# Splines: one more block in flight, tile loads ahead of stores, statistics on ScalarE, and the first spline's leaky ReLU on ScalarE and GpSimd

## The edit

- The edges' steps from `rows` to `reduction` run one block later against the gathers (`product` lag 2 instead of 1, `rows`, `spread`, `columns` lag 1 instead of 0), and each engine's list has a new order. States go straight into the kept array HS; the copy through `hs` is gone.
- The node tiles have a ring of four load buffers, and the store of a tile is issued behind the load of a later one.
- The statistics (a sum and a sum of squares) come from two ScalarE activations with an accumulated output in place of VectorE's batch statistics.
- In spline 1 the leaky ReLU is made of Relu(0.99 z) and 0.01 z on ScalarE, and GpSimd adds the two and the tile in two additions.
- The weights of the three splines are loaded and reordered during layer 0. Some scratch arrays move into others that are free at that time.

```diff
             def weights(i, k, j):
+                if i == 4:
+                    for l in range(3):
+                        for k2 in range(KS):
+                            e.dma_start(g["Wk"][32 * k2:32 * k2 + 32, l], g["a"][f"W{l + 1}"][16 * k2:16 * k2 + 16].rearrange("k c o -> c k o")).then_inc(s["ws"], 16)
...
+            def spline_weights(i, k, j):
+                if i == BLOCKS // 2:
+                    e.wait_ge(s["ws"], 16 * 3 * KS)
+                    for l in range(3):
+                        e.copy(g["Wl"][:, l], g["Wk"][:, l].rearrange("p k f -> p f k"))
...
@@ -1064,19 +1077,24 @@
     a, V, BD, sb, psum, ident = g["a"], g["V"], g["BD"], g["sb"], g["psum"], g["ident"]
     HS, MSG, basis = g["HS"], g["MSG"], g["basis"]
     with ExitStack() as c:
-        s = sems(c, nc, f"sp{l}", "w wp " + GATHER + " yi0 yi1 yo0 yo1 ex ev lk ey hs hsd t1 t4 cf tt ttc y prod red m mw "
+        s = sems(c, nc, f"sp{l}", GATHER + " yi0 yi1 yi2 yi3 yo0 yo1 ex ev lk ey hs zs t1 t4 cf tt ttc y prod red m mw "
                  "zh zr zv zl zy st ag")
         px, pt = psum(c, "px", [P, P]), psum(c, "ptm", [P, P])
         ptt = psum(c, "ptt", [P, Q, P])
         py = [psum(c, f"py{n}", [P, BANK]) for n in range(3)]
         bank = (0, 1, 2, 1)
         pm, pz = psum(c, "pm", [P, P]), psum(c, "pz", [P, NB])
-        Wk, Wl = sb(c, "Wk", [P, 16, F]), sb(c, "Wl", [P, F, 16])
-        gx = sb(c, "gx", [P, 2, Q, F])
-        v, lk, hs = sb(c, "v", [P, P]), sb(c, "lk", [P, P]), sb(c, "hs", [P, P])
+        Wl = g["Wl"][:, l - 1]
+        if l > 1:
+            gx, v, lk = sb(c, "gx", [P, 2, Q, F]), sb(c, "v", [P, P]), sb(c, "lk", [P, P])
+        if l == 1:
+            seen, zs = sb(c, "seen", [P, 2, NB], BF16), g["early"][:, 0:2 * NB].rearrange("p (k c) -> p k c", k=2)
+        else:
+            seen = g["early"][:, 0:NB].bitcast(BF16).rearrange("p (k c) -> p k c", k=2)
+        parts = sb(c, "parts", [P, 2])
         T4, cf = sb(c, "T4", [P, Q, KS, F]), sb(c, "cf", [P, 2, Q, KS, KS])
         TT, prod, msg = sb(c, "TT", [P, 2, Q, P]), sb(c, "prod", [P, 2, F, 16]), sb(c, "msg", [P, Q, F])
-        yz, zv = sb(c, "yz", [P, 2, NB]), sb(c, "zv", [P, 2, NB])
+        yz, zv = sb(c, "yz", [P, RING, NB]), sb(c, "zv", [P, 2, NB])
         A, C = V[f"a{l - 1}"], V[f"c{l - 1}"]
         block = c.enter_context(nc.Block())
 
@@ -1086,35 +1104,34 @@
                 gather(e, s, k, i, g["ptrI"], g["runs"][0], gx, s["ex"])
 
             def dense(i, k, j):
-                after(e, s["zl"] if l < 3 else s["zv"], i + 1)
-                e.tensor_tensor(zv[:, k], zv[:, k], yz[:, k], ALU.add).then_inc(s["zy"], 1)
+                after(e, s["zl"] if l == 2 else s["zv"], i + 1)
+                if l == 1:
+                    e.tensor_tensor(zs[:, k], zs[:, k], yz[:, i % RING], ALU.add).then_inc(s["zl"], 1)
+                    e.wait_ge(s["zl"], i + 1)
+                    e.tensor_tensor(zv[:, k], zv[:, k], zs[:, k], ALU.add).then_inc(s["zy"], 1)
+                    return
+                e.tensor_tensor(zv[:, k], zv[:, k], yz[:, i % RING], ALU.add).then_inc(s["zy"], 1)
             staged(e, *([(0, sources)] if l > 1 else []), (1, dense))
 
         @block.sync
         def _(e):
-            Ws = a[f"W{l}"]
-            for k2 in range(KS):
-                e.dma_start(Wk[32 * k2:32 * k2 + 32], Ws[16 * k2:16 * k2 + 16].rearrange("k c o -> c k o")).then_inc(s["w"], 16)
-
             def load(i, k, j):
-                after(e, s["zy"], i - 1)
-                e.dma_start(yz[:, k], g["yf"][bass.ds(i + (l - 1) * BLOCKS, 1)].rearrange("b p c -> (b p) c")).then_inc(s[f"yi{k}"], 16)
+                after(e, s["zy"], i - RING + 1)
+                e.dma_start(yz[:, i % RING], g["yf"][bass.ds(i + (l - 1) * BLOCKS, 1)].rearrange("b p c -> (b p) c")).then_inc(s[f"yi{i % RING}"], 16)
 
             def store(i, k, j):
                 after(e, s["zy"], i + 1)
                 e.dma_start(g["yf"][bass.ds(i + l * BLOCKS, 1)].rearrange("b p c -> (b p) c"), zv[:, k]).then_inc(s[f"yo{k}"], 16)
-            staged(e, (0, load), (1, store))
+            staged(e, (0, load), (RING, store))
             for k in range(2):
                 e.wait_ge(s[f"yo{k}"], 16 * (BLOCKS // 2))
 
         @block.tensor
         def _(e):
-            e.wait_ge(s["wp"], 1)
-
             def dense(i, k, j):
                 after(e, s["zh"], i + 1)
                 after(e, s["zv"], i)
-                e.matmul(pz[:, :], BD[f"R{l}"], yz[:, k], start=True, stop=True).then_inc(s["zr"], 1)
+                e.matmul(pz[:, :], BD[f"R{l}"], yz[:, i % RING], start=True, stop=True).then_inc(s["zr"], 1)
 
             def sources(i, k, j):
                 after(e, s[f"got{k}"], 64 * j)
@@ -1123,9 +1140,10 @@
                 e.matmul(px[:, :], gx[:, k, :, :], ident, start=False, stop=True).then_inc(s["ex"], 1)
 
             def rows(i, k, j):
-                after(e, s["hs"], i + 1)
+                if l > 1:
+                    after(e, s["hs"], i + 1)
                 after(e, s["t4"], i)
-                e.transpose(pt[:, :], hs[:, :], ident).then_inc(s["t1"], 1)
+                e.transpose(pt[:, :], at(HS, i), ident).then_inc(s["t1"], 1)
 
             def columns(i, k, j):
                 after(e, s["t4"], i + 1)
@@ -1147,18 +1165,18 @@
                 after(e, s["red"], Q * (i + 1))
                 after(e, s["mw"], i)
                 e.transpose(pm[:, :], msg[:, :, :], ident).then_inc(s["m"], 1)
-            tile = [(1, product(q)) for q in range(Q)]
-            staged(e, tile[0], (2, messages), *([(0, sources)] if l > 1 else []), tile[1], tile[2], (0, rows), tile[3], (0, columns),
-                   (0, dense))
+            tile = [(2, product(q)) for q in range(Q)]
+            staged(e, (1, rows), tile[0], (1, columns), tile[1], (3, messages), *([(0, sources)] if l > 1 else []), tile[2], (0, dense), tile[3])
 
         @block.scalar
         def _(e):
-            e.wait_ge(s["w"], 64)
-            e.copy(Wl[:, :, :], Wk[:, :, :].rearrange("p k f -> p f k")).then_inc(s["wp"], 1)
+            e.activation(parts[:, 0:1], V[f"b{l}"], ACT.Identity, scale=SLOPE).then_inc(s["zs"], 1)
+            e.activation(parts[:, 1:2], V[f"b{l}"], ACT.Identity, scale=1.0 - SLOPE).then_inc(s["zs"], 1)
+            e.wait_ge(s["zs"], 2)
 
             def norm(i, k, j):
-                after(e, s[f"yi{k}"], 16 * j)
-                e.activation(yz[:, k], yz[:, k], ACT.Identity, bias=C, scale=A).then_inc(s["zh"], 1)
+                e.wait_ge(s[f"yi{i % RING}"], 16 * (i // RING + 1))
+                e.activation(yz[:, i % RING], yz[:, i % RING], ACT.Identity, bias=C, scale=A).then_inc(s["zh"], 1)
 
             def layer(i, k, j):
                 after(e, s["ex"], i + 1)
@@ -1167,9 +1185,7 @@
 
             def states(i, k, j):
                 after(e, s["ey"], i + 1)
-                after(e, s["t1"], i)
-                after(e, s["hsd"], i)
-                e.activation(hs[:, :], lk[:, :], ACT.Identity, bias=C, scale=A).then_inc(s["hs"], 1)
+                e.activation(at(HS, i), lk[:, :], ACT.Identity, bias=C, scale=A).then_inc(s["hs"], 1)
 
             def columns(i, k, j):
                 after(e, s["tt"], i + 1)
@@ -1180,8 +1196,20 @@
                 after(e, s["zr"], i + 1)
                 after(e, s["st"], i - 1)
                 after(e, s[f"yo{k}"], 16 * (j - 1))
-                e.activation(zv[:, k], pz[:, :], ACT.Identity, bias=V[f"b{l}"]).then_inc(s["zv"], 1)
-            staged(e, *([(1, layer), (1, states)] if l > 1 else []), (1, columns), (0, norm), (1, dense))
+                if l == 1:
+                    after(e, s["zy"], i - 1)
+                    e.activation(zs[:, k], pz[:, :], ACT.Relu, bias=parts[:, 1:2], scale=1.0 - SLOPE)
+                    e.activation(zv[:, k], pz[:, :], ACT.Identity, bias=parts[:, 0:1], scale=SLOPE).then_inc(s["zv"], 1)
+                else:
+                    e.activation(zv[:, k], pz[:, :], ACT.Identity, bias=V[f"b{l}"]).then_inc(s["zv"], 1)
+
+            def statistics(i, k, j):
+                after(e, s["zy"], i + 1)
+                after(e, s["st"], i)
+                e.activation(seen[:, 0], zv[:, k], ACT.Identity, accum_out=g["stats"][:, i, 0:1])
+                e.activation(seen[:, 1], zv[:, k], ACT.Square, accum_out=g["stats"][:, i, 1:2]).then_inc(s["st"], 1)
+
+            staged(e, (1, dense), (1, columns), *([(0, layer), (0, states)] if l > 1 else []), (0, norm), (2, statistics))
 
         @block.vector
         def _(e):
@@ -1194,14 +1222,6 @@
             def residual(i, k, j):
                 after(e, s["lk"], i + 1)
                 e.tensor_tensor(lk[:, :], lk[:, :], at(HS, i), ALU.add).then_inc(s["ey"], 1)
-
-            def states(i, k, j):
-                if l > 1:
-                    after(e, s["hs"], i + 1)
-                    copy(e, at(HS, i), hs[:, :]).then_inc(s["hsd"], 1)
-                else:
-                    after(e, s["t1"], i)
```

(46 more changed lines are left out.)

## The program it belongs to

```python
def _sconv(x, src, dst, basis, wi, W, R, b):
    z = einsum('nc,kco->nko', x, W)                     # 64 kernels of 32x32
    msg = sum over s of basis[:, s] * z[src, wi[:, s]]  # 8 corners of a 4x4x4 grid
    agg = segment_sum(msg, dst) / clip(cnt, 1)
    return agg + x @ R + b

x = _bn(_leaky(_sconv(x, src, dst, basis, wi, W1, R1, b1)) + x, g1, be1)
x = _bn(_leaky(_sconv(x, src, dst, basis, wi, W2, R2, b2)) + x, g2, be2)
x = _bn(       _sconv(x, src, dst, basis, wi, W3, R3, b3)  + x, g3, be3)
```

## The kernel as it stood

| | |
|---|---|
| median of 3 runs | 4579.04 us (4578.92 to 4589.01) |
| the profiled execution | 4544.6 us, span 4542.8 us |
| VectorE busy | 3301.8 us (73%) |
| TensorE busy | 2796.7 us (62%) |
| GpSimd busy | 2647.4 us (58%) |
| ScalarE busy | 1459.5 us (32%) |
| VectorE product and reduction of a spline (L1233, L1242) | 683 and 681 ns each |
| VectorE leaky ReLU, statistics, copy of states in spline 1 (L1220, L1224, L160) | 679, 676 and 220 ns |
| in the timeline of spline 2: start of VectorE's spread (L1216) to the first matmul behind the four transposes (L1134) | 2013.52 to 2014.74 us |

### One profiled run, no edit

How to read it: one execution, slowest core, us unless ns; L and a number is a source line. 1 busy time by engine, 2 the same in 40 slices (tenths; PEclk the granted TensorE clock), 3 DMA queues, 4 the chain that set the end, 5 groups by cost and what they waited for, 6 DMA issues and landing times. The chain is left out here.

```text
span 4542.8 us, 45858 instructions
## 1 busy us (share of the span) xinstructions
PE 2796.7 (62%) x11009; PEld 1576.9 (35%) x11009; DVE 3301.8 (73%) x7249; ACT 1459.5 (32%) x3159; POOL 2647.4 (58%) x2658
## 2 busy tenths in 40 slices
PE   1655554455467764777647776555477677578753
PEld 1544443222223233323333333333133233256643
DVE  2767674766689998999888888656588688767521
ACT  1555553333322222333223332223234334223221
POOL 4788876777711126555466665766455355477476
PEclk9555555667789998999989999655688788889876
DMA  7333332343322211444214442599674463389300
GB/s 188 54 50 47 49 50 45 101 106 102 97 73 65 67 53 38 64 67 68 51 36 72 71 67 53 43 64 65 65 83 77 57 81 72 52 38 37 17 11 10
DMA packets 371099, 284.81 MB, mean 63 GB/s; under 512 B 127330, under 2 KB 369924, under 8 KB 370151
## 3 DMA queue, kind: packets, MB, share of 16 engines
q0 software_dynamic: 92896, 35.52, 23.4%
q1 hardware_dynamic: 275678, 229.23, 17.4%
q10 hardware_dynamic: 2264, 17.12, 1.1%
HBM read 165.54 MB, written 132.81 MB: 66 GB/s over the span
## 5 line engine op out<-in xcount | busy, mean ns | idle before, releaser
L202 POOL DMA_INDIRECT gx<-runs,ptrI x800 | 757.2, 946 | 489.2 <-issue 219.2
L1143 PE MATMUL py<-Wl,TT 128*128 128x512 f32 x1200 | 623.6, 623 | 30.1 <-DVE prod L1233 30.1
L1090 POOL TENSOR_TENSOR zv<-zv,yz 128x500 f32<-128x500 f32 x150 | 186.6, 1244 | 607.5 <-DVE zv L1220 490.3
L189 POOL DMA_INDIRECT gx<-runs,ptrI x400 | 381.8, 954 | 140.7 <-issue 95.3
L1233 DVE TENSOR_TENSOR prod<-py,cf 128x512 f32<-128x512 f32 x600 | 409.7, 683 | 21.6 <-PE py L1143 18.5
L1242 DVE TENSOR_REDUCE msg<-prod 128x32 f32<-128x512 f32 x600 | 408.5, 681 | 20.6
L681 POOL DMA_INDIRECT table<-av,ai x200 | 324.7, 1623 | 113.4 <-issue 56.7
L1143 PEld LDWEIGHTS py<-Wl,TT 128*128 128x128 f32 x1200 | 206.2, 201 | 239.0 <-ACT TT L1177 95.2
L174 DVE RECIPROCAL sd<-sd 128x256 f32<-128x256 f32 (+1 forms) x150 | 222.4, 1483 | 55.5 <-ACT sd L111 53.3
L1177 ACT COPY TT<-ptt 128x512 f32<-128x512 f32 x150 | 87.9, 586 | 537.0 <-PE ptt L1134 537.0
L297 POOL DMA_INDIRECT HDW<-in_x,inI x200 | 205.9, 1029 | 90.9 <-issue 60.1
(11 more groups left out here) (389 smaller groups left out, 7501.1 us busy)
## 6 DMA issues: line engine op xcount, KB each, us to landing
yz<-yf SPq DMA_DIRECT2D x150, 250.0 KB, 2.9
yf<-zv SPq DMA_DIRECT2D x150, 250.0 KB, 2.4
runs<-ag SPq DMA_DIRECT2D x300, 64.0 KB, 1.5
gx<-runs,ptrI POOLq DMA_INDIRECT x1200, 5.4
row<-srcflat SPq DMA_DIRECT2D x200, 64.0 KB
xi<-xsd SPq DMA_DIRECT2D x100, 128.0 KB, 10.5
table<-in_x ACTq DMA_DIRECT2D x1, 12500.0 KB, 42.7
tb<-table SPq DMA_DIRECT2D x50, 250.0 KB
```

What stands on the lines that cost most here:

```text
L189: e.indirect_dma_start(dst[:, k, q, :], None, src, index_column(table, i, q)).then_inc(s[f"got{k}"], 16)
L202: e.indirect_dma_start(dst[:, r, q, :], None, src, index_column(table, i, q)).then_inc(s[f"got{r}"], 16)
L1090: e.tensor_tensor(zv[:, k], zv[:, k], yz[:, k], ALU.add).then_inc(s["zy"], 1)
L1143: e.matmul(py[bank[q]][:, :], TT[:, k, q, :], Wl[:, :, :], start=True, stop=True).then_inc(s["y"], 1)
```

## Timing with the edit

Change in run time: +5.1%.

The changed kernel took 4818.34 us in the median (4814.29 to 4826.53, 4 runs), the one before 4578.98 us (4577.05 to 4589.01): a ratio of 1.0509 (95% interval 1.0492 to 1.0527), 239 us slower. The forecast was 4629 us, range 4550 to 4690. The profiled execution of the changed kernel took 4816.57 us, its span is 4814.6 us.

A forecast was written before the change was run, and what follows sets the result against it. The prediction took a closed chain through TensorE, ScalarE and VectorE to bound splines 2 and 3. Its terms, -40 +35 +55 +9 -8, gave about +50 us: 4629 us, range 4550 to 4690.

The forecast's parts named there:

- closed chain: Splines 2 and 3: dense matmul waits for norm behind states and residual; 9.4 to 9.5 us a block, above 8.71 and 8.29.
- the matmul on the neighbours' rows to the edge states: Link within the forecast loop of one block in splines 2 and 3, from neighbour matmul to states, put at 2.54 us.
- spline 2 was priced like spline 3: Both splines got one block sum of 9.4 to 9.5 us; forecast losses about 35 us in the second, 55 in the third.
- spline 1 gained nothing: First spline: 1.58 us of work leaves VectorE, partly overlapped, second product waits for TensorE; forecast gain 0.8 us a block, 40 us.
- the small terms: Longer pipeline filling over three splines costs some 9 us; weight transposes moved to layer 0 give back about 8 us.
- The gathers: Gathers wait for the addition ahead of them as before; forecast to add nothing on average.
- VectorE's load would set the pace: If norm reaches TensorE in time, splines 2 and 3 take about 7.6 and 7.1 us, kernel 4430 us; chance of faster 0.16.

## Looking back

### Why the direction was right and the size wrong

**The main cause.** The changed kernel is 239 us slower (4818.34 against 4578.98 us) because in splines 2 and 3 each block runs through one closed chain over three engines. On ScalarE the normalization of the node tile stood behind the scaling of the edge states, and on TensorE the dense matmul that needs this tile stood ahead of the last of the four products of a block further on in the pipeline. With the normalization alone moved ahead of the two edge steps, the kernel took 4603.93 us instead of 4818.34, and the periods of splines 2 and 3 fell from 11.58 and 10.20 us to 9.73 and 7.79. A second link of the chain is the transpose of the messages, which had come to stand behind the second product on TensorE: moved ahead of it alone, the kernel took 4636.76 us. With both moves it took 4491.68 us, 1.8% less than the kernel before the change. So nothing else in the change is needed to explain the loss.

**Right: the direction and, in the main, the chain.** The prediction said that the dense matmul would wait for the normalization, which waits behind the scaling of the states for VectorE's residual, and put the closed chain of one block at 9.4 to 9.5 us. In spline 3 a block at a granted clock of 1.00 took 9.29 us. One link was another than forecast, so the close agreement is in part luck: the sum went from the matmul on the neighbours' rows to the edge states in 2.54 us, taken from a block of the kernel before. In the new one VectorE's leaky ReLU of the edge states did not wait for that matmul; it stood behind the first reduction and the second product in VectorE's list, and the reduction had waited 1.13 us for the transposed messages. With this transpose alone moved ahead, spline 3 fell from 10.20 to 9.36 us a block. The Trainium skill, "PSUM — Partial Sum Buffer", section "Engine vs sequencer instructions", says of ScalarE, VectorE and GpSimd that their queues are strict FIFO; the trace agrees: ScalarE's normalization, which does not depend on the states, started only 0.40 us after them, and with the order turned the dense matmul's wait of 2.29 us was gone.

**Wrong: the clock.** The sum took every TensorE term at full clock and named no cost for a lower one. Over splines 2 and 3, first to last block, the granted clock was 0.97 and 0.99 before the change and 0.84 and 0.89 after it, where TensorE waited mostly 3.5 and 2.3 us in each block for the normalized tile. The mean period of spline 3 was 10.20 us against 9.29 at clock 1.00, that of spline 2 11.58 against 10.54: 0.91 and 1.04 us a block, by estimate about 95 us over both (49 x 1.95). This is the largest term left out. With the normalization moved ahead, this wait was gone and the clock came back to 0.93 and 0.97; that the wait made it fall is a reading of these numbers, as no run changed the clock alone. The Trainium skill, "TensorE: Matmul & The Clock Gate", section "What's actually happening", names two states of the clock, 1.2 and 2.4 GHz; the trace agrees, with the dense matmul of 1.11 us at a granted clock of 1.00 and 1.95 us at one of 0.53. By that rule, a chain with TensorE in it is to be priced at both levels.

**Wrong: spline 2 was priced like spline 3.** The forecast gave both 9.4 us. In spline 2 VectorE's leaky ReLU (0.6 us) also stands in the chain, between its first reduction and its second product, and the leaky ReLU of the edge states, 0.28 us long, took 0.95 beside GpSimd's addition. At clock 1.00 that made 10.54 us, 1.1 us or 55 us in all above the forecast. With the 0.8 us a block or 48 us by which spline 1 missed (below), the three misses come to some 198 us by estimate, against the 189 us between the forecast loss of 50 us and the measured one of 239.

**Wrong: spline 1 gained nothing.** The forecast took 0.8 us a block off it for the work that left VectorE (leaky ReLU, statistics, a copy, 1.58 us by length), 40 us in all. The period went from 7.75 to 7.92 us, 8 us more in all. (The forecast read the period before as 7.7 us; its 45 additions in 350 us give 7.78. No term of the sum used it.) The step that failed is where VectorE waits: the forecast had it wait at its second product, for TensorE, but its products waited for TensorE 2.2 us in all 50 blocks. The wait is at the first reduction, which may only overwrite `msg` once TensorE has transposed that of the block before, and this transpose now stands behind the second product: 60.5 us over 47 blocks, 1.12 us in most. Besides, `factors`, 0.21 us long, took 0.85 us or more beside GpSimd's additions in 31 blocks, those at a granted clock of 1.00. In the others, at 0.79, the addition came later and missed it, but the wait for the transpose was 1.3 to 2.1 us; nearly all blocks of either kind took 7.98 us. With the transpose moved ahead, both went away and the period was 6.63 us, 1.1 us below that of the kernel before: the saving that was forecast was there, hidden behind one position in a list.

**In part open: the small terms.** Filling a pipeline that is one block longer, and moving the weights' transposes to layer 0, were forecast to cancel (+9 and -8 us); no measured time stood behind either term. Outside the three splines the profiled execution of the changed kernel took 37 us more than that of the kernel before: 6 ahead of the first, 10 between them, 21 behind the third. The first spline began at 1283.6 us before the change, at 1289.9 us after it, and at 1277.6 to 1283.5 us in the four variants of the changed kernel, so those 6 us are no loss; with both moves the gaps between the splines were only 2 us longer in all than before the change. So the two terms may well cancel. The time behind the third spline, 1762.5 us before the change, was 1781.8 to 1786.0 us in all five executions with it. These 21 us stay open: the profiled execution before was 34 us below its median, and no run tells how much of them the change made. The gathers were forecast to add nothing, and in 400 us of spline 2 TensorE waited for them 6.2 us in all. That holds only while the longer chain hides them: with both moves its weight loads waited 97.0 us for them in 420 us of spline 2.

**The rivals.** That VectorE's load would set the pace, with 7.6 and 7.1 us in splines 2 and 3 and a kernel of 4430 us, failed in the changed kernel. With the two moves it came near, at 4491.68 us: spline 3 took 7.61 us a block with VectorE busy 86%, but spline 2 took 9.07 us with VectorE busy 79%, where TensorE waited for the gathers. That the two statistics activations made ScalarE late was tried by giving them back to VectorE: splines 2 and 3 kept 11.52 and 10.17 us a block, and the kernel took 4917.73 us.

### To carry to other kernels

In a pipeline of fixed lists, write down for every step of the new order which step of another engine it waits for, the reuse of single buffers included, and close the loop from a step to itself one block later: its length is a floor of the period, however little any engine has to do (here 9.29 us, with no engine busy over 6.55). A step that depends on little and that others wait for (here the normalization of a loaded tile) goes ahead of steps that wait. Then price TensorE's part of the chain at the lower clock as well, since here TensorE, which waited in every block, did not keep the high one.

### What the hardware showed unexpectedly

- A VectorE instruction with two inputs in SBUF is held while GpSimd adds. `factors` (128x64) took 0.85 us instead of 0.21, and `layer` (128x128) 0.95 instead of 0.28, each ending some 0.1 us after GpSimd's addition of 1.24 us. In the three splines of the changed kernel the 31 `factors` that started during an addition took 0.85 to 0.92 us, the others 0.21 in the median; of `layer`, 47 started during one and took 0.95 us in the median, the others 0.28. In spline 1:

```profile
1507.22 1.24 POOL L1109 TENSOR_TENSOR early<-early,yz 128x500 f32<-128x500 f32 x1 [5.42 <-ACT zv L1202]
1507.68 0.85 DVE L1230 TENSOR_TENSOR cf<-basis 128x64 f32<-128x64 f32 x1
1508.46 0.68 DVE L1249 TENSOR_TENSOR prod<-py,cf 128x512 f32<-128x512 f32 x1
1508.54 1.24 POOL L1111 TENSOR_TENSOR zv<-zv,early 128x500 f32<-128x500 f32 x1
1509.17 0.69 DVE L1258 TENSOR_REDUCE msg<-prod 128x32 f32<-128x512 f32 x1
```

  The reduction, with one SBUF input, and the product, whose other input is in PSUM, keep their 0.69 and 0.68 us beside an addition. The Trainium skill, "GPSIMD Engine Reference", section "Specifications", says that GpSimd shares its SBUF interfaces with VectorE and contends with VectorE instructions in a 2-port mode or with two SBUF inputs; the trace agrees, and here the short instruction waits for the end of the long one.

- The clock's price can be larger than that of the work that brings it. With the statistics back on VectorE, 0.6 us more of its work in each block, spline 1 went from 7.92 to 10.02 us a block and its granted clock from 0.92 to 0.84. Two early blocks at a granted clock of 1.00 took 8.56 us, only the 0.6 us more; from the fifth on all were at 0.83 and took 10.1 to 10.3 us. That the longer waits of TensorE made the clock fall, and the fall made them longer, is a reading of these numbers; no run separates them.
